# New places for the small stages between the scans of a selective-scan and feed-forward block

### Which function is being tuned?

```python
x = x + _layernorm(_L0_attn_ref(_layernorm(x), ...))
x = x + _layernorm(_L0_ffn_ref(_layernorm(x), ...))

def _L0_attn_ref(x, W_in, W_x, W_dt, b_dt, ...):
    xz = jnp.einsum('bld,ed->ble', x, W_in)
    x_path, z = jnp.split(xz, 2, axis=-1)
    x_path = jax.nn.silu(x_path)
    ssm = jnp.einsum('ble,se->bls', x_path, W_x)      # 16 B, 16 C, dt_in, lam_in
    Bn, Cn = _rmsnorm(B_raw + B_bias, B_norm_w), _rmsnorm(C_raw + C_bias, C_norm_w)
    dt = jax.nn.softplus(dt_in * W_dt[:, 0] + b_dt)
    lam = jax.nn.sigmoid(lam_in)
    angles = jnp.cumsum(jnp.mean(dt, -1, keepdims=True), axis=1) * jax.nn.softplus(rope_freqs)
    Br, Cr = _rope(Bn, cos(angles), sin(angles)), _rope(Cn, ...)
    dA = jnp.exp(A[None, None] * dt[..., None])
    Bx = Br[:, :, None, :] * x_path[..., None]
    u = (1 - lam) * dt * dA * Bx_prev + lam * dt * Bx
    # over the tokens: h = dA * h + u;  y = sum_n(h * C)
    y = (y + x_path * D) * jax.nn.silu(z)
    return jnp.einsum('ble,de->bld', y, W_out)

def _L0_ffn_ref(x, ...):
    h = gelu(layer_norm(x) @ ternary_quant(w1).T + b1)
    return layer_norm(h) @ ternary_quant(w2).T + b2
```

### Which lines change?

Only the tables change. Among others GpSimd's rotation (`rope`) goes from the step of `angles` to the one behind it, VectorE's copy of ssm from -16 to -15 while GpSimd's `bc`, which reads it, stays at -16, many stages of ScalarE move by one to six steps, many TensorE stages change step or bank, the load of a chunk's x goes from -33 to -11 in the order of the DMA queue, the store of the output from 78 to 70, and in group m=2 VectorE multiplies pair 2 in place of pair 3. The last columns of B (`blast`) are saved at 22 and loaded at 27 in place of 17.

```diff
--- before.py
+++ after.py
@@ -19,20 +19,20 @@
 MAGIC = float(1.5 * 2 ** 23)
 SCAN_TABLE = "natural_log_exp_and_others"
 
-DVE_PAIRS = ((4,), (1, 6), (3, 5, 6), (1, 6))
+DVE_PAIRS = ((4,), (1, 6), (2, 5, 6), (1, 6))
 
 
 
 FILLS = (
-    ("lw0", -3, 1), ("lq0", -3, 2), ("lw1", -2, 1), ("lq1", 0, 2), ("lw2", 5, 1), ("lq2", 4, 2), ("lw3", 14, 0),
-    ("lq3", 16, 0), ("wt0", -3, 0), ("wt1", 9, 0), ("wt2", 14, 2), ("wt3", 22, 1), ("gt0", 14, 1), ("gt1", 19, 0),
-    ("gt2", 27, 0), ("gt3", 38, 3), ("z0", 4, 0), ("z1", 6, 1), ("z2", 8, 0), ("z3", 7, 3), ("out0", 44, 2),
-    ("out1", 41, 3), ("xt0", -21, 2), ("xt1", -21, 1), ("px0", -20, 0), ("px1", -19, 1), ("px2", -19, 2),
-    ("px3", -19, 0), ("prep_w", -20, 2), ("prep_bias", -9, 3), ("prep_mean", 2, 3), ("r34", -18, 3), ("dtp", -16, 1),
-    ("ssm", -17, 3), ("dT0", -15, 2), ("dT1", -14, 1), ("dT2", -13, 0), ("dT3", -12, 1), ("cum", -11, 1),
-    ("rowt", -8, 0), ("ncs", -8, 1), ("ht0", 47, 1), ("ht1", 47, 3), ("up00", 48, 2), ("up01", 52, 3),
-    ("up02", 48, 3), ("up03", 48, 1), ("dn0a", 54, 2), ("dn0b", 54, 3), ("up10", 52, 0), ("up11", 57, 1),
-    ("up12", 58, 1), ("up13", 60, 3), ("dn1a", 63, 1), ("dn1b", 63, 3),
+    ("lw0", -3, 1), ("lq0", -2, 2), ("lw1", -4, 0), ("lq1", 2, 2), ("lw2", 6, 1), ("lq2", 7, 2), ("lw3", 15, 1),
+    ("lq3", 17, 0), ("wt0", -1, 0), ("wt1", 9, 1), ("wt2", 14, 0), ("wt3", 21, 1), ("gt0", 14, 1), ("gt1", 20, 3),
+    ("gt2", 29, 3), ("gt3", 36, 2), ("z0", 4, 0), ("z1", 8, 1), ("z2", 8, 0), ("z3", 6, 3), ("out0", 42, 2),
+    ("out1", 41, 0), ("xt0", -21, 3), ("xt1", -20, 2), ("px0", -20, 0), ("px1", -19, 1), ("px2", -20, 3),
+    ("px3", -19, 2), ("prep_w", -20, 2), ("prep_bias", -11, 3), ("prep_mean", 2, 3), ("r34", -18, 3), ("dtp", -16, 1),
+    ("ssm", -16, 3), ("dT0", -14, 2), ("dT1", -13, 1), ("dT2", -13, 0), ("dT3", -13, 2), ("cum", -12, 1),
+    ("rowt", -8, 0), ("ncs", -8, 1), ("ht0", 47, 3), ("ht1", 47, 2), ("up00", 49, 2), ("up01", 52, 2),
+    ("up02", 51, 3), ("up03", 49, 3), ("dn0a", 54, 2), ("dn0b", 54, 3), ("up10", 52, 0), ("up11", 59, 1),
+    ("up12", 57, 0), ("up13", 61, 2), ("dn1a", 64, 3), ("dn1b", 64, 1),
 )
 
 TAIL_FILLS = (
@@ -41,29 +41,29 @@
 )
 
 PE_AT = {
-    "dn0": (54, 54, 54), "dn1": (63, 64, 65), "sq0": 55, "sq1": 66,
+    "dn0": (54, 54, 54), "dn1": (64, 64, 65), "sq0": 55, "sq1": 66,
 }
 ACT_AT = {
-    "ssm_rows": -17, "fac_x": -23, "fac_bc": -14, "fac_attn": 45, "fac_ffn": 46, "fac_hid0": 57, "fac_hid1": 67,
-    "fac_last0": 58, "fac_last1": 68, "norm_x": -23, "move_x": -21, "silu_x": -19, "lam": -13, "turned": -13,
-    "qdiag": -5, "soft": -16, "sines": -10, "rows": -8, "diag0": -4, "diag1": 0, "diag2": 5, "diag3": 2, "w0": -1,
-    "w1": 9, "w2": 16, "w3": 24, "g0": 15, "g1": 19, "g2": 28, "g3": 39, "silu_z": 8, "ffn_norm": 46, "move_h": 48,
-    "up00": 49, "up01": 52, "up02": 50, "up03": 49, "gelu0": 53, "sq0": 56, "up10": 56, "up11": 57, "up12": 59,
-    "up13": 62, "gelu1": 62, "sq1": 66,
+    "ssm_rows": -17, "fac_x": -22, "fac_bc": -14, "fac_attn": 43, "fac_ffn": 44, "fac_hid0": 58, "fac_hid1": 67,
+    "fac_last0": 59, "fac_last1": 68, "norm_x": -22, "move_x": -21, "silu_x": -18, "lam": -12, "turned": -13,
+    "qdiag": -6, "soft": -15, "sines": -9, "rows": -7, "diag0": -4, "diag1": -4, "diag2": -1, "diag3": 1, "w0": 0,
+    "w1": 9, "w2": 15, "w3": 22, "g0": 15, "g1": 20, "g2": 29, "g3": 38, "silu_z": 8, "ffn_norm": 45, "move_h": 48,
+    "up00": 49, "up01": 53, "up02": 51, "up03": 50, "gelu0": 53, "sq0": 56, "up10": 57, "up11": 59, "up12": 59,
+    "up13": 61, "gelu1": 62, "sq1": 66,
 }
 DVE_AT = {
-    "x_stats": -23, "ssm": -16, "squares": -15, "cb": -8, "sums": -12, "cum": -11, "lambda": -7, "w0": -3, "q0": -2,
-    "w1": -2, "q1": 2, "w2": 6, "q2": 8, "w3": 15, "q3": 16, "blast": 17, "attn_sum": 45, "hid0": 57, "hid_out0": 58,
-    "hid1": 67, "hid_out1": 68, "last_sum0": 59, "last_sum1": 69,
+    "x_stats": -23, "ssm": -15, "squares": -14, "cb": -7, "sums": -12, "cum": -11, "lambda": -6, "w0": -2, "q0": -1,
+    "w1": -2, "q1": 3, "w2": 7, "q2": 8, "w3": 16, "q3": 18, "blast": 22, "attn_sum": 44, "hid0": 57, "hid_out0": 58,
+    "hid1": 67, "hid_out1": 68, "last_sum0": 60, "last_sum1": 69,
 }
 POOL_AT = {
-    "bc": -16, "scale_bc": -14, "angles": -10, "rope": -10,
+    "bc": -16, "scale_bc": -13, "angles": -10, "rope": -9,
 }
 PREP_AT = {
     "abs": -20, "w1": -20, "w2": -17, "gain": -1, "bias": 2, "mean": 4,
 }
 SP_AT = {
-    "x": -33, "rows": -14, "pieces": -10, "blast": 17, "res": 47, "out": 78,
+    "x": -11, "rows": -11, "pieces": -7, "blast": 27, "res": 50, "out": 70,
 }
```

### What did one profiled run look like?

One profiled execution on the slowest core, in us unless ns is written; L12 is line 12 of the kernel. 1 busy time (PEld: TensorE's weight loads), 2 busy tenths in 40 slices (PEclk: granted clock), 3 DMA queues, 4 the chain that ended last, 5 costly groups with the idle time before them and its releaser, 6 DMA issues.

```text
span 2200.1 us, 35148 instructions
## 1 busy us (share of the span) xinstructions
PE 1979.2 (90%) x12514; PEld 1639.7 (75%) x12514; DVE 1869.2 (85%) x3161; ACT 1744.5 (79%) x3449; POOL 1918.3 (87%) x1204
## 2 busy tenths in 40 slices
PE   4686999999999999999999999999999999999887
PEld 2556687777868778786877878677787877778776
DVE  4878899898988989898897989989898998989871
ACT  4475797878888787887879788787888878788666
POOL 0699999898998989899898989989898998989960
PEclk8798999999999999999999999999999999999999
DMA  2304022040402204040220403013040310404000
GB/s 84 145 1 155 1 81 85 1 165 1 145 20 70 96 1 164 1 145 20 68 97 1 164 1 144 21 29 137 1 145 20 115 51 10 155 1 145 20 1 20
DMA packets 76159, 150.03 MB, mean 68 GB/s; under 512 B 16209, under 2 KB 42321, under 8 KB 75729
## 3 DMA queue, kind: packets, MB, share of 16 engines
q1 hardware_dynamic: 75984, 147.81, 19.5%
HBM read 138.34 MB, written 9.44 MB: 67 GB/s over the span
## 4 chain that ended last, share of the span: by engine, by line
POOL 32%; PE 23%; DVE 19%; ACT 17%; issue 7%; SPq 0%; DMA 0%; POOLq 0%; DVEq 0%; ACTq 0%
POOL ring L1628 17%; POOL ring L1635 13%; DVE ring L1254 10%; PE psum_y L617 5%; PE psum_f L498 5%; DVE psum_da L1254 3%; PE psum_f L632 3%; PE psum_da L601 2%; ACT dt L1015 2%; ACT psum_da L931 2%; ACT ring L931 2%; PE psum_f L671 2%; DVE ring L1262 1%; PE psum_f L485 1%; PE psum_f L539 1%
## 5 line engine op out<-in xcount | busy, mean ns | idle before, releaser
L1635 POOL TENSOR_TENSOR ring<-ring,bcb 128x1024 f32<-128x1024 f32 x384 | 906.9, 2368 | 123.9 <-DVE state L1266 121.9
L1628 POOL TENSOR_TENSOR ring<-ws_sb,bcb 128x1024 f32<-128x1024 f32 x384 | 908.7, 2373 | 9.9 <-DMA bcb<-rows 9.9
L931 ACT ACTIVATE psum_da<-dt,a_sb 128x512 f32<-128x512 f32 x768 | 514.6, 685 | 195.0 <-DVE ring L1254 148.1
L1254 DVE TENSOR_TENSOR_SCAN ring<-psum_da,state,ring 128x512 f32<-128x512 f32 x476 | 584.0, 1268 | 61.7 <-ACT psum_da L931 56.6
L617 PE MATMUL psum_y<-ident,ring 128*128 128x128 f32 x4096 | 529.0, 275 | 62.0 <-POOL ring L1635 61.7
L617 PEld LDWEIGHTS psum_y<-ident,ring 128*128 128x128 f32 x4096 | 467.3, 142 | 148.5 <-POOL ring L1635 104.4
L1254 DVE TENSOR_TENSOR_SCAN ring<-ring,state,psum_da 128x512 f32<-128x512 f32 x196 | 239.9, 1266 | 25.7 <-ACT ring L931 20.0
L1254 DVE TENSOR_TENSOR_SCAN psum_da<-psum_da,state,ring 128x512 f32<-128x512 f32 x196 | 251.3, 1282 | 4.6 <-POOL ring L1628 4.6
L661 PE MATMUL psum_f<-h_t,w_sb 128*128 128x256 f32 x1000 | 232.0, 382 | 11.0 <-DVE oms L1294 6.0
L671 PE MATMUL psum_f<-w_sb,wide 128*128 128x257 f32 x960 | 220.0, 382 | 0.4 <-issue 0.4
L661 PEld LDWEIGHTS psum_f<-h_t,w_sb 128*128 128x128 f32 x1000 | 183.8, 190 | 47.5 <-issue 10.6
(11 more groups left out here) (232 smaller groups left out, 3077.2 us busy)
## 6 DMA issues: line engine op xcount, KB each, us to landing
bcb<-rows SPq DMA_DIRECT2D x192, 512.0 KB, 6.0
bcb<-rows SPq DMA_DIRECT2D x64, 256.0 KB, 3.7
x_in<-x SPq DMA_DIRECT2D x17, 512.0 KB, 5.3
x<-x SPq DMA_DIRECT2D x15, 512.0 KB, 3.9
out<-x SPq DMA_DIRECT2D x15, 512.0 KB, 2.9
w_sb<-w SPq DMA_DIRECT2D x2, 1024.0 KB, 8.5
w_in_sb<-w_in SPq DMA_DIRECT2D x1, 1024.0 KB, 5.4
rows<-rows_sb SPq DMA_DIRECT2D x16, 64.0 KB, 1.6
```

Of the source, the lines that this page charges most:

```text
L931: e.activation(dst, dt_of(c, m), ACT.Exp, scale=a_sb[:, m, 2 * i + a:2 * i + a + 1]).then_inc(s_da, 1)
L1254: e.tensor_tensor_scan(dst, in0, in1, 0.0 if first(c) else state[:, m, n:n + 1], ALU.mult, ALU.add).then_inc(s_scan, 1)
L1628: e.tensor_tensor(ring[:, p % RING, :, :], wb, bcb[:, 2 * i:2 * i + 2, 0, :], ALU.mult).then_inc(s_u, 1)
L1635: e.tensor_tensor(ring[:, p % RING, :, :], ring[:, p % RING, :, :], bcb[:, 2 * i:2 * i + 2, 1, :], ALU.mult).then_inc(s_p_pool, 1)
```

### What were the times without the change?

| | before |
|---|---|
| time, median of 3 | 2199.79 us (2198.55 to 2200.21) |
| profiled execution, its time and span | 2201.9 us, 2200.1 us |
| PE, matmul | 1979.2 us busy, 90% |
| DVE (VectorE) | 1869.2 us, 85% |
| ACT (ScalarE) | 1744.5 us, 79% |
| POOL (GpSimd) | 1918.3 us, 87% |
| chain that ended last | POOL 32%, PE 23%, DVE 19%, ACT 17%, issue 7% |

### What happened to the run time?

Run time went down by 1.6%.

The changed kernel takes 2166.7 us (2165.09 to 2168.12), beside 2200.0 us before: ratio 0.9844, interval 0.9827 to 0.9862, or 33.3 us less. The profiled spans are 2165.2 and 2200.1 us.

A forecast was written before the change was run, and what follows sets the result against it. GpSimd, busy 120.69 of 130 us, was taken to set the pace, with operation counts unchanged, so only waiting could change. Sine wait -12, state waits -8 and ssm copy +9 summed to -11 us: 2189 us, range 2165 to 2212.

The forecast's parts named there:

- the rotation: On GpSimd, one step behind the angles: hides the sine wait, about 0.8 us a chunk, -12 us.
- the swapped pair: In group m=2, pair 2 for 3 takes a GpSimd multiply at step 18, returns one at 19; within the -8 us.
- ScalarE's stages and the pair cut the waits for the state: GpSimd's waits at steps 15 to 18, 2.31 and 2.90 us, shrink by 0.5 us a chunk, -8 us.
- VectorE's copy of ssm, which GpSimd's first operation on B and C reads: Copied one step later, it puts GpSimd work behind a scan: about +1.2 us, half counted, +9 us.
- The later load of x: In the DMA queue: the load still has some three steps left; no time added to the sum.
- The forecast's way to a slower kernel: Ssm copy costs 1.2 us in 16 chunks, +19 us, ScalarE gives nothing back: 2219 us; chance of slower 0.28.

### Why was the prediction right in direction and wrong in size?

The forecast was 2189 us (2165 to 2212), 11 us faster, and the kernel took 2166.7 us, 33.3 us faster. The direction and the kind of gain (GpSimd's idle time between the scans, nothing in the busy times) were right; the size was out by a factor of three, and two of the named parts (the rotation, the swapped pair) do not carry it.

**What set the outcome.** In each chunk GpSimd catches up with VectorE's scans at steps 13 to 19 and stands idle until VectorE hands on a state. Before the change it stood 3.57 us at step 17, because two waits lay one over the other: VectorE waited 2.5 us for a product of TensorE inside a small stage (q3), and ScalarE was for 6.0 us at softplus and its two table loads ahead of the decays of step 18. The change moves softplus one step and q3 two steps later, and what hangs on softplus (turned dt, rotation, rows, lambda) with them. The decays of step 18 then come ahead of softplus, GpSimd's wait at 17 goes from 3.57 us to nothing, and 1.43 us at step 19 and 1.0 us for the input w of the next channel group come back; steps 17 to 19 take 14.0 in place of 16.1 us. With q3 alone one step later the time stayed (ratio 1.000) and the wait moved to the decays. With softplus put back in the changed kernel VectorE waited 5.3 us for those decays in each chunk, and the kernel took 2239.7 us, 73 us more.

The second part is the stages of steps 9 to 14 (normalisation and silu of the next x later, output projection and its factors earlier). Put back in the changed kernel they cost 12 us (2178.8 beside 2166.7 us), or 1.0 of the 2.1 us that an undisturbed chunk had gained. The parts overlap: without these stages the rest of the change takes 2.3 us a chunk off steps 17 to 31, with them 1.5 us, and the stages take 1.9 us off steps 9 to 16; steps 0 to 8 grow by 1.3 us either way.

**The sum behind the forecast, term by term.**

- *The rotation one step later hides the sine wait, -12 us.* The wait did go (11.9 us to nothing), but moved alone it made the kernel 18.6 us slower (2220.45 us), since VectorE's sum of the products of B and C then waited 1.8 us a chunk for GpSimd and held the scan of step 25. The term was read from one row of one engine and took for granted that nothing waits for the rotation. It is gained only with that sum moved too.
- *ScalarE's stages and the pair cut the waits for the state by 0.5 us a chunk, -8 us.* This is the step that failed, a term that was mis-sized: those waits fell from 100.4 to 66.8 us between 220 and 2000 us, 33.6 us, some 2.4 us a chunk. The forecast had the two waits of 2.31 and 2.90 us before it and gave a tenth of them; it did not follow them back to q3's product and the softplus. The chunk it read is also the shortest of the steady ones (chunk 8, 128.0 us); in the mean the two waits are 3.10 and 3.57 us.
- *Pair 2 takes a multiply from GpSimd at step 18 and so helps.* It does not: alone in the kernel before it cost 12 us, and with pair 3 put back the changed kernel took 2164.8 us, no more than its 2166.7 us.
- *VectorE's copy of ssm, which GpSimd's first operation on B and C reads, comes behind a scan and costs half of 1.2 us a chunk, +9 us.* The wait is there, and is 0.2 us a chunk (2.9 us in 14). With the stages of steps 9 to 14 put back, GpSimd being early there, it was 1.4 us.
- *The later load of x costs nothing.* So it was: between 220 and 2000 us no engine of the changed kernel waits for a DMA.
- *Left out:* a new wait of GpSimd for the w of the next group, 13.9 us in 14 chunks, and 5.9 us more at the start and the end of the span.
- *Left out:* two long chunks of the kernel before, 1.6 and 4.4 us above the usual 129.1 us, which the changed kernel hasn't: up to 6 us of the 35 in the profiled spans. Of the 4.4 us, 2.0 came from a four-column scan of VectorE that took 2.37 in place of 0.27 us, held until a GpSimd multiply ended that had started 0.01 us before it. TensorE stood 2.18 us behind it, and then the granted clock fell (0.51 from 1459 to 1466 us, that is 1.2 GHz for nearly all of it), with 2.0 us more lost behind the fall. The 1.6 us follow a fall of 3.4 us. No run isolates either.

The forecast's way to a slower kernel (the ssm copy at its full 1.2 us a chunk, 19 us) had a mechanism that the runs show, stages that lose by being later, with a price that they make look small: the pair, the rotation and the stages of steps 9 to 14, each changed alone in the kernel before, cost 12, 19 and 65 us.

**What stays open.** Softplus and q3 together in the kernel before did remove GpSimd's wait at 17 (steps 17 and 18 took 7.6 in place of 11.4 us), but the kernel took 2264.4 us, because the sums of dt and the sines were then late at their old places; of 5.1 us more a chunk, 2.0 are the four-column scan held by GpSimd's multiply in every chunk from chunk 2 on. Which smallest set of moves keeps the gain wasn't found: q3 was never put back in the changed kernel, and the moves of rotation, lambda, the feed-forward stages and the DMA order were not put back either. Nor is it shown why steps 0 to 8 take 1.3 us more.

### What carries over to other kernels?

In a kernel of engines that take their small stages in program order, a visible wait may lie over another: before one is priced, see when the next input of the same instruction was ready (here the decays, 3.5 us later). Places of such stages are not worth anything one by one; a stage goes with its PSUM bank, with what reads it, and with the long stages of the engine that feeds the same scan, and of six parts moved in the kernel before without the others, q3 cost nothing and the other five 12 to 116 us. Try a part by putting it back in the changed kernel as well as alone in the old one: the two answered differently for the stages of steps 9 to 14 (12 us lost when put back, and 65 us lost when moved alone), and the step-by-step lengths of the scans said where. Compare them by the undisturbed chunk: some 6 us of this gain are two long chunks of the kernel before.

### What did the runs show that was not expected?

- A PSUM bank that TensorE wants while the copy out of it is still queued behind ScalarE's silu stops TensorE for 2.9 us a chunk, and the delay grows on the way: 4.7 us at VectorE, in a kernel that is 65 us slower.
- A busy engine can be a held one: VectorE's four-column scan with both inputs in SBUF took 0.23 us undisturbed and up to 2.38 us beside GpSimd's multiplies, ending 0.02 to 0.03 us behind a GpSimd operation in all 149 cases in which it took longer. In one kernel (pair 2 alone) it took 0.7 us too long in each chunk and in two others (softplus one step later) 2.1 us, and the profile counts that as busy time.
- The stretches of a chunk touch each other little: with the stages of steps 9 to 14 put back in the changed kernel, steps 9 to 16 took 36.3 us, as in the kernel before, and steps 0 to 8 kept 31.0 us, as in the changed one (steps 17 to 31 took 60.7 in place of 61.5 us); with softplus put back, steps 9 to 16 kept their 34.4 us while steps 17 to 31 grew by 5.1 us.
- TensorE's clock fell near 1459 us in the kernel before and in the one with q3 alone later (133.5 us for that chunk in both), each time behind the same held scan of 2.37 us and the stop of TensorE after it; the changed kernel has neither.
